# A graph layer's prologue in another order: weights, node blocks, splits and gathers rearranged

## The edit

`blocks_before` gives 3, 9 and 14 blocks for steps 0, 1 and 2 (before: 7, 11 and 16) and spreads the rest evenly; step -1 has none. SyncE loads node block 0, waits for W1, loads block 1, stores the table `same`, waits for W2, and only then loads blocks 2 and 3, `b2` (before on ScalarE's queue) and the tail. In the programs of ScalarE and VectorE all weight splits come ahead of the x splits, the degree scan goes behind group 0's splits, and the tail's statistics move to after step 0. TensorE computes the first quarter of `layer1` of group 0 ahead of group 1's transposes, and turns the degree table in step 0 in place of step -1. In steps 0 and 1 GpSimd issues all eight gathers within the first two quarters of the step.

```diff
--- before.py
+++ after.py
@@ -43,12 +43,14 @@
 HOLD = FILL_STEPS + 1
 ROWS_WITH_GATHERS = 168
 AHEAD = 3
-FIRST_BLOCKS = 7
+EARLY_BLOCKS = (3, 9, 14)
 
 
 def blocks_before(u):
 
-    return FIRST_BLOCKS + (BLOCKS - FIRST_BLOCKS) * u // FILL_STEPS
+    if u < 2:
+        return EARLY_BLOCKS[u]
+    return EARLY_BLOCKS[2] + (BLOCKS - EARLY_BLOCKS[2]) * (u - 2) // (FILL_STEPS - 2)
 
 
 def rows_before(u):
@@ -225,7 +227,7 @@
             if phase != "fill":
                 return []
             if u < 0:
-                return [(b, b % SLOTS, b // SLOTS) for b in range(AHEAD, FIRST_BLOCKS)]
+                return []
             return [(b, b % SLOTS, b // SLOTS) for b in range(blocks_before(u), blocks_before(u + 1))]
 
         def row_parts(u, phase):
@@ -279,11 +281,16 @@
             sp.dma_start(dst_int[0:1, 1:EROW + 2], dst[0:EROW + 1].rearrange("(q e) -> q e", q=1)).then_inc(dst_in, 16)
             sp.dma_start(dst_int[FULL:EROWS, 0:REST + 1],
                          dst[FULL * EROW - 1:EDGES].rearrange("(q e) -> q e", q=1)).then_inc(dst_in, 16)
-            for b in range(SLOTS - 1):
-                load_block((b, b, 0))
-            sp.dma_start(tail, x[BLOCKS * BLOCK:NODES, :].rearrange("(p r) f -> p r f", p=TAIL)).then_inc(tail_in, 16)
+            load_block((0, 0, 0))
+            sp.wait_ge(w1_in, 16)
+            load_block((1, 1, 0))
             sp.wait_ge(same_ready, 1)
             sp.dma_start(same_dram.rearrange("(q e) -> q e", e=EROW), same_bf[:, :]).then_inc(same_out, 16)
+            sp.wait_ge(w2_in, 16)
+            for b in range(2, SLOTS - 1):
+                load_block((b, b, 0))
+            sp.dma_start(b2_row[:, :], b2.partition_broadcast(P)).then_inc(b2_in, 16)
+            sp.dma_start(tail, x[BLOCKS * BLOCK:NODES, :].rearrange("(p r) f -> p r f", p=TAIL)).then_inc(tail_in, 16)
             for blk in ahead_blocks():
                 b = blk[0] + SLOTS - 1
                 store_block(blk)
@@ -377,8 +384,11 @@
                 if gathers:
                     gather_start(u + 2, par)
                 for c in range(HC):
-                    if gathers:
+                    if gathers and u > 1:
                         gather(u + 2, par, c)
+                    elif gathers and c < 2:
+                        gather(u + 2, par, 2 * c)
+                        gather(u + 2, par, 2 * c + 1)
                     if phase == "fill":
                         for blk in blocks[c]:
                             normalise_rows(before(blk))
@@ -408,7 +418,6 @@
             act.dma_start(w2_raw, W2.rearrange("(c p) n -> p c n", p=P)).then_inc(w2_in, 16)
             with nc.allow_non_contiguous_dma(reason="512 biases, once"):
                 act.dma_start(b1_col[:, :], b1.rearrange("(c p) -> p c", p=P)).then_inc(b1_in, 16)
-            act.dma_start(b2_row[:, :], b2.partition_broadcast(P)).then_inc(b2_in, 16)
 
             def root(blk):
                 b, slot, _ = blk
@@ -427,6 +436,9 @@
                 last.then_inc(n_act, 1)
 
             def normalise_tail():
+                act.wait_ge(tail_var, 1)
+                nc.scalar.activation(t_std[:, :], t_stats[:, :, 2], ACT.Sqrt, bias=eps[0:TAIL, :], scale=1.0 / FEAT)\
+                    .then_inc(tail_root, 1)
                 act.wait_ge(tail_ready, 1)
                 for n in range(NODE_ROWS):
                     last = nc.scalar.activation(tail[:, n], tail[:, n], ACT.Identity, bias=t_shift[:, n:n + 1],
@@ -468,19 +480,16 @@
             nc.scalar.activation(w1_hi[:, 2:4], w1_raw[:, 2:4], ACT.Copy).then_inc(w_hi, 1)
             act.wait_ge(w_diff, 1)
             nc.scalar.activation(w1_hi[:, 0:2], w1_raw[:, 0:2], ACT.Copy).then_inc(w_hi, 1)
+            act.wait_ge(w2_in, 16)
+            nc.scalar.activation(w2_hi[:, :, :], w2_raw, ACT.Copy).then_inc(w_hi, 1)
             split_x(0, 0, 0)
             split_x(0, 0, 1)
-            act.wait_ge(w2_in, 16)
-            nc.scalar.activation(w2_hi[:, :, :], w2_raw, ACT.Copy).then_inc(w_hi, 1)
             root((0, 0, 0))
             normalise_rows((0, 0, 0))
-            root((1, 1, 0))
             split_x(0, 0, 2)
             split_x(0, 0, 3)
+            root((1, 1, 0))
             normalise_rows((1, 1, 0))
-            act.wait_ge(tail_var, 1)
-            nc.scalar.activation(t_std[:, :], t_stats[:, :, 2], ACT.Sqrt, bias=eps[0:TAIL, :], scale=1.0 / FEAT)\
-                .then_inc(tail_root, 1)
             act.wait_ge(b1_in, 16)
 
             def step(u, par, phase):
@@ -595,12 +604,14 @@
                 if u == 1:
                     pe.wait_ge(cols_ready, 4)
                 for c in range(HC):
+                    if u == 0 and c != 1:
+                        layer1(u, par, c)
                     if live(u + 1) and c % 2 == 0:
                         turn_x(u + 1, 1 - par, c)
                         turn_x(u + 1, 1 - par, c + 1)
-                    if u < 0 and c == 1:
+                    if u == 0 and c == 1:
                         turn_table(3, deg_row)
-                    if live(u):
+                    if live(u) and (u > 0 or c == 1):
                         layer1(u, par, c)
                     if c < 2 and live(u - 1):
                         layer2(u - 1, 1 - par, c + 2)
@@ -691,37 +702,39 @@
             chained(nc.vector.tensor_copy(ends_same[:, :], l1[0:1, 0, 0:EROWS]))
             nc.vector.tensor_tensor_scan(carries[0:1, 1:EROWS + 1], ends_same[:, :], l1[0:1, 0, P:P + EROWS], 0.0,
                                          ALU.mult, ALU.add).then_inc(carry_ready, 1)
-            columns(2, put[:, :, :]).then_inc(cols_ready, 1)
             dve.wait_ge(w_hi, 1)
             nc.vector.tensor_tensor(w1_lo[:, 2:4], w1_raw[:, 2:4], w1_hi[:, 2:4].bitcast(F32), ALU.subtract)\
                 .then_inc(w_lo, 1)
+            dve.wait_ge(w_hi, 2)
+            nc.vector.tensor_tensor(w1_lo[:, 0:2], w1_raw[:, 0:2], w1_hi[:, 0:2].bitcast(F32), ALU.subtract)\
+                .then_inc(w_lo, 1)
+            columns(2, put[:, :, :]).then_inc(cols_ready, 1)
+            dve.wait_ge(w_hi, 3)
+            nc.vector.tensor_tensor(w2_lo[:, :, :], w2_raw, w2_hi[:, :, :].bitcast(F32), ALU.subtract).then_inc(w_lo, 1)
+            block_stats((0, 0, 0))
+            split_x(0, 0, 0)
+            split_x(0, 0, 1)
+            block_scale((0, 0, 0))
+            block_stats((1, 1, 0))
+            split_x(0, 0, 2)
+            split_x(0, 0, 3)
             dve.wait_ge(carry_turned, 1)
             chained(nc.vector.tensor_copy(carry[:, :], l1[0:EROWS, 1, 0:1]))
             nc.vector.tensor_tensor_scan(deg_row[:, :], same_row[:, :], ones_row[:, :], carry[:, 0:1],
                                          ALU.mult, ALU.add).then_inc(rows_ready, 1)
-            block_stats((0, 0, 0))
-            dve.wait_ge(w_hi, 2)
-            nc.vector.tensor_tensor(w1_lo[:, 0:2], w1_raw[:, 0:2], w1_hi[:, 0:2].bitcast(F32), ALU.subtract)\
-                .then_inc(w_lo, 1)
-            split_x(0, 0, 0)
-            split_x(0, 0, 1)
-            dve.wait_ge(w_hi, 3)
-            nc.vector.tensor_tensor(w2_lo[:, :, :], w2_raw, w2_hi[:, :, :].bitcast(F32), ALU.subtract).then_inc(w_lo, 1)
-            block_scale((0, 0, 0))
-            block_stats((1, 1, 0))
-            split_x(0, 0, 2)
-            split_x(0, 0, 3)
             block_scale((1, 1, 0))
             block_stats((2, 2, 0))
-            dve.wait_ge(tail_in, 16)
-            for n in range(0, NODE_ROWS, 2):
-                last = pair_stats(t_stats[:, n:n + 2], tail[:, n:n + 2])
-            last.then_inc(tail_var, 1)
-            dve.wait_ge(tail_root, 1)
-            nc.vector.reciprocal(t_rstd[:, :], t_std[:, :]).then_inc(tail_chain, 1)
-            dve.wait_ge(tail_chain, 1)
-            nc.vector.scalar_tensor_tensor(out=t_shift[:, :], in0=t_stats[:, :, 1], scalar=-1.0, in1=t_rstd[:, :],
-                                           op0=ALU.mult, op1=ALU.mult).then_inc(tail_ready, 1)
+
+            def tail_scale():
+                dve.wait_ge(tail_in, 16)
+                for n in range(0, NODE_ROWS, 2):
+                    last = pair_stats(t_stats[:, n:n + 2], tail[:, n:n + 2])
+                last.then_inc(tail_var, 1)
+                dve.wait_ge(tail_root, 1)
+                nc.vector.reciprocal(t_rstd[:, :], t_std[:, :]).then_inc(tail_chain, 1)
+                dve.wait_ge(tail_chain, 1)
+                nc.vector.scalar_tensor_tensor(out=t_shift[:, :], in0=t_stats[:, :, 1], scalar=-1.0, in1=t_rstd[:, :],
+                                               op0=ALU.mult, op1=ALU.mult).then_inc(tail_ready, 1)
 
             def add_residual(s, par):
                 dve.wait_ge(xi_in[par], landed(s, par, 16 * TILES))
@@ -835,6 +848,7 @@
                     edge_stats(u - 1, 1 - par)
 
             def finish_degrees():
+                tail_scale()
                 columns(3, inv_deg[:, :, :]).then_inc(cols_ready, 1)
                 dve.wait_ge(cols_ready, 4)
```

## The program it belongs to

```python
# x (50000, 256) f32; 25000 edges (src, dst), sorted by dst; W1 (512, 512); W2 (512, 256)
x_i, x_j = x[dst], x[src]
feat = concatenate([x_i, x_j - x_i], axis=-1)
h = relu(feat @ W1 + b1)
msg = h @ W2 + b2
agg = segment_sum(msg, dst, 50000) / (segment_sum(1, dst, 50000) + 1e-8)
out = layernorm(x + agg)          # over the 256 features, eps 1e-5, no scale or shift
```

## Where the time went without the edit

| | |
|---|---|
| time, median of 3 (lowest to highest) | 1003.05 us (1001.48 to 1004.5) |
| profiled execution: its time, its span | 1001.66 us, 999.8 us |
| TensorE matmul, busy | 944.1 us (94%) |
| VectorE, ScalarE, GpSimd, busy | 719.8, 629.3, 703.0 us |
| mean granted clock of TensorE | 0.983 |
| moved by DMA | 181.04 MB |

### Its profile

The page is one execution under the profiler, slowest core; times in us unless marked ns, Lnnn a source line. Parts: engine busy times, 40 slices in busy tenths (PEclk is TensorE's granted clock), DMA queues, the critical chain, the costliest instruction groups (busy, mean ns, idle before and its releaser), DMA issues.

```text
span 999.8 us, 14153 instructions
## 1 busy us (share of the span) xinstructions
PE 944.1 (94%) x4715; PEld 791.3 (79%) x4715; DVE 719.8 (72%) x1339; ACT 629.3 (63%) x1235; POOL 703.0 (70%) x711
## 2 busy tenths in 40 slices
PE   2599999999999999999999999999999999999991
PEld 1478888888888888878888888888888888888891
DVE  5669999989989999866566566666656656656553
ACT  3777787787777777765555555555555555555662
POOL 6557666666666666557777777777777777777764
PEclk9799999999999999999999999999999999999996
DMA  7999889989989989822222323332333333333321
GB/s 234 310 315 312 307 302 316 314 308 309 321 303 312 318 305 315 294 75 73 80 76 82 95 85 88 98 95 90 96 98 95 96 102 94 95 104 100 94 85 52
DMA packets 65557, 181.04 MB, mean 181 GB/s; under 512 B 14245, under 2 KB 22074, under 8 KB 65484
## 3 DMA queue, kind: packets, MB, share of 16 engines
q1 hardware_dynamic: 35416, 108.99, 30.5%
q0 software_dynamic: 28224, 69.34, 23.4%
q10 hardware_dynamic: 1844, 1.81, 0.6%
HBM read 110.91 MB, written 76.94 MB: 188 GB/s over the span
## 4 chain that ended last, share of the span: by engine, by line
PE 86%; DMA 3%; ACT 3%; DVE 2%; issue 2%; POOL 2%; POOLq 0%; ACTq 0%; DVEq 0%
PE l L559 17%; PE l L555 17%; PE l L557 17%; PE turn L545 8%; PE l L571 8%; PE l L569 8%; PE l L570 8%; PE l L587 4%; DMA xj<-in_x_dram,take 1%; POOL out_dram L352 1%; ACT node L425 1%; DMA xi<-in_x_dram,take 1%; ACT l L445 1%; DVE n_stats L659 1%; DMA node<-in_x_dram 1%
## 5 line engine op out<-in xcount | busy, mean ns | idle before, releaser
L555 PE MATMUL l<-xt_hi,w_hi 128*128 128x512 f32 (+1 forms) x784 | 315.3, 402 | 0.0
L559 PE MATMUL l<-xt_hi,w_lo 128*128 128x512 f32 (+1 forms) x784 | 307.2, 392 | 0.0
L557 PE MATMUL l<-xt_lo,w_hi 128*128 128x512 f32 (+1 forms) x784 | 306.3, 391 | 0.0
L444 ACT ACTIVATE h_hi<-l,b_col 128x512 fp32r<-128x512 f32 x196 | 134.3, 685 | 255.5 <-PE l L559 255.0
L737 DVE TENSOR_TENSOR h_lo<-l,h_hi 128x512 fp32r<-128x512 f32 x196 | 135.3, 690 | 182.5 <-ACT l L445 182.5
L352 POOL DMA_INDIRECT out_dram<-hold,put x196 | 202.6, 1033 | 64.0 <-issue 57.3
L345 POOL DMA_INDIRECT xj<-in_x_dram,take x196 | 208.1, 1061 | 53.8 <-issue 45.2
L345 POOL DMA_INDIRECT xi<-in_x_dram,take x196 | 191.5, 977 | 76.6 <-issue 43.7
L425 ACT ACTIVATE node<-node,n_shift,n_rstd 128x256 f32<-128x256 f32 x294 | 155.2, 594 | 46.9 <-DVE n_shift L673 46.9
L678 DVE TENSOR_TENSOR xt_lo<-turn,xt_hi 128x512 fp32r<-128x512 f32 x196 | 133.4, 681 | 57.4 <-ACT xt_hi L439 57.0
L559 PEld LDWEIGHTS l<-xt_hi,w_lo 128*128 128x128 f32 x784 | 148.1, 189 | 31.4
(11 more groups left out here) (76 smaller groups left out, 873.8 us busy)
## 6 DMA issues: line engine op xcount, KB each, us to landing
node<-in_x_dram SPq DMA_DIRECT2D x97, 512.0 KB, 6.3
out_dram<-node SPq DMA_DIRECT2D x97, 512.0 KB, 5.0
same<-same_dram SPq DMA_DIRECT2D x49, 128.0 KB, 3.3
xi<-in_x_dram,take POOLq DMA_INDIRECT x196, 3.0
xj<-in_x_dram,take POOLq DMA_INDIRECT x196, 3.7
out_dram<-hold,put POOLq DMA_INDIRECT x196, 2.4
hold<-in_L_gnn_W_dram ACTq DMA_DIRECT2D x1, 1024.0 KB, 11.6
hold<-in_L_gnn_W_dram ACTq DMA_DIRECT2D x1, 512.0 KB, 15.0
```

The costliest lines, as they stand in the source:

```text
L555: nc.tensor.matmul(l1[:, c % 2, cut], w1_hi[:, k, cols], xt_hi[:, par, k, cut], start=(k == 0), stop=False)
L557: nc.tensor.matmul(l1[:, c % 2, cut], w1_hi[:, k, cols], xt_lo[:, par, k, cut], start=False, stop=False)
L559: last = nc.tensor.matmul(l1[:, c % 2, cut], w1_lo[:, k, cols], xt_hi[:, par, k, cut], start=False, stop=(k == KC - 1))
```

## Measured

Change in run time: +0.25%.

| | before | changed |
|---|---|---|
| time, median (lowest to highest) | 1003.05 us (1001.48 to 1004.5) | 1005.95 us (1003.21 to 1007.07) |
| ratio to before, 95% interval | | 1.0025 (1.0017 to 1.0032) |
| profiled execution: its time, its span | 1001.66, 999.8 us | 1006.43, 1004.6 us |

What follows compares the result with a forecast made beforehand. TensorE, starved until 58 us and then busy 378.34 of 380 us, was taken as the bound, so start savings reach the end. Gains 5 + 4 + 2 + 1 = 12 us, less 1 to 2: 1003 - 10.5 = 992.5 us, between 986 and 1000.

Steps and rivals of the forecast that it cites:

- a start 12 us shorter: Up to group 1's first matmul: gains of 5 + 4 + 2 + 1 = 12 us, group 1 beginning near 47 us.
- what is given back: Later steps: two blocks fewer done by step 2, so 4.6 blocks a step instead of 4.5, costing 1 to 2 us.
- most of 2.2 us: TensorE's wait for the degree column: mostly freed by turning the column behind the first product, counted as 2 us.
- The first product: Group 0's first product on TensorE: begins at about 23 us instead of 28.61, a gain of 5 us.
- ScalarE's four blocks less two: Ahead of group 1's x splits: four blocks leave step -1, step 0 gets six instead of four; about 4 us gained.
- The clock: TensorE's clock, 0.50 of full speed in 40 to 45 us: recovers sooner, a gain of perhaps 1 us.
- The way to the other side: Early gathers queue behind step 0's six blocks, 18 fill steps each half a microsecond late; about 1003.5 us; slower 0.06.

## Review

### Why the prediction was wrong

It said 992.5 us, from a start 12 us shorter less 1 to 2 us in the later steps. Measured were 1005.95 us, 0.25% more than before.

**The main cause.** TensorE's program has, at the start of step 1, a wait for the degree column (`inv_deg`, by which the sums over edges are divided), which VectorE copies out only after all its work of step 0. Before the change that wait cost 2.2 us. The change ended TensorE's step 0 at 47.7 in place of 55.5 us, but the column was copied out by 57.4 us, before by 57.7, and the wait grew to 9.8 us. With that one wait moved to where the PSUM bank that it guards (a part of TensorE's result memory) is first written, two quarters later, the changed kernel took 1001.06 us and group 1 began at 52.34 in place of 59.11 us. The second cause, 3.3 us in the later steps, stands below under what is given back.

The number of blocks is not what kept the column at 57 us: nine blocks stand ahead of it in VectorE's program, before eleven. With the new block counts alone, in the kernel before, the column let TensorE go on at 53.63 us, and with the counts of before and all else changed at 58.31. So the rest of the change delays it. In the changed kernel's chain of waits block 7 waits for a slot that is stored and loaded again (38.04 to 50.48 us), and the tail's statistics, which were done by 31 us before, come last and take 1.9 us (55.18 to 57.10); how much each part costs was not separated by a run.

**The step that failed first** is the one that put the degree column down as a gain: "most of 2.2 us" was to be freed, because the column is turned behind the first product. That looked at when TensorE makes the column and not at when VectorE copies it out. It also broke the sum: the gains ahead of that wait were added up as if all of them arrived, while the end of the wait was VectorE's and moved by 0.3 us. The forecast took 2 us of gain where the trace has a wait 7.6 us longer, which took back nearly all of the 7.8 us by which step 0 ended sooner.

**The first product.** It was to begin near 23 us, for 5 us of gain; it began at 28.66 us. W1 did come early (8.85 us; 9 to 10 were said). But the gathers of x_i were to land 2 to 4 us sooner and landed 2.2 us later (19.98 for 17.80). The fourth of them was issued by 13.69 us, before by 11.92, and the node loads that had been ahead of the gathers were let go at 10.4 to 12.5 us, among them. With those loads held back until x_i had landed, x_i came 4.8 us sooner and the loads then ran beside the gathers of x_j; the product gained 0.65 us. That the product no longer stands behind the transposes of group 1 did come true, but was worth 1.6 us (27.01 to 28.61 before). And ScalarE still scaled block 0 between the second and third split, where the forecast counted nothing; with block 0 behind the splits the product began at 26.44 us.

**ScalarE's four blocks less two.** The term of about 4 us has a run close to it: with the new block counts alone, in the kernel before, group 1 was ready sooner and the start 4.1 us shorter. That the size agrees is in part luck: step 0 ended 6.2 us sooner there (49.39 for 55.55), and the degree wait, 4.2 us for 2.2, took 2.0 back. The same run loses 3.3 us later, for a net time that can't be told from before (ratio 1.0011, 0.9998 to 1.0024).

**The clock.** The forecast had about 1 us. The granted clock in 40 to 45 us rose from 0.50 to 1.00 of full speed, but the idle 9.8 us behind it brought it down again (0.65 in 50 to 60 us, 0.84 in 60 to 70), so nothing was left at group 1: its matmuls start 0.43 us apart until 63.1 us (in the kernel before until 62.0) and 0.23 us apart from then on.

**What is given back** was forecast at 1 to 2 us and measured 3.3. That later steps would carry more than VectorE has room for was right; the size was not, and the busy share (338 of 380 us) hid how little room there was. In VectorE's timeline of the changed kernel, the last split of x in steps 5, 6 and 7:

```profile
154.81 0.69 DVE L689 TENSOR_TENSOR xt_lo<-turn,xt_hi 128x512 fp32r<-128x512 f32 x1 [0.32 <-ACT xt_hi L451]
...
174.73 0.69 DVE L689 TENSOR_TENSOR xt_lo<-turn,xt_hi 128x512 fp32r<-128x512 f32 x1 [0.29 <-ACT xt_hi L451]
...
192.66 0.69 DVE L689 TENSOR_TENSOR xt_lo<-turn,xt_hi 128x512 fp32r<-128x512 f32 x1 [0.28 <-ACT xt_hi L451]
```

A step of five blocks took VectorE, with its waits for ScalarE, 19.92 us (174.73 - 154.81), one of four 17.93, and a step of TensorE 19.03 (190.34 - 171.31 in the kernel before). Four and five in turn, as before, average 18.93 and fit. The new counts put 83 blocks into 18 steps, eleven of five and seven of four: 19.15 us on average, an estimate from these two steps, or 2.1 us too much in all. The new counts are 4, 5, 4, 5, 5, 4, 5, 4, 5, 5 and so on, and behind each pair of fives TensorE waits for a split, as here in step 7:

```profile
174.43 0.60 PE L554 MATMUL turn<-ident,xi 128*128 128x128 f32 x4
175.48 0.66 PE L554 MATMUL turn<-ident,xi 128*128 128x128 f32 x4 [0.45 <-DVE xt_lo L689]
```

From the first of these transposes to the next product it took 1.47 us (174.43 to 175.90), in the kernel before 0.80 (173.57 to 174.37). There are four such pairs (steps 5 and 6, 10 and 11, 15 and 16, 18 and 19) and four slips, of 0.8 to 0.9 us each. With the counts of before in the changed kernel all four were gone.

**The way to the other side** that the prediction named (gathers queueing behind step 0's blocks, each fill step late by half a microsecond) gave 1003.5 us; its own sum is short, as 18 times half a microsecond is 9 us and not the 12 it gave back. That 1003.5 lies nearer to the measured time than the forecast is luck. Fill steps do fall behind, though four of them and for VectorE's work; the DMA engines were hardly busier there (share 0.89 for 0.88). The larger loss, the degree wait, was not among its rivals.

Two things stay open, as no run has them: the kernel before with the degree wait moved, which by its wait of 2.2 us could come to about the 1001 us of the changed kernel with the wait moved, and a kernel with the wait moved and with counts of four and five in turn, which needs 16 blocks ahead of step 2 again.

### What to carry to other kernels

When a change lets one engine finish a stage sooner, go through every wait at the start of its next stage, and ask of each releaser where in its own in-order program it stands after the change; a 2 us wait in the profile before became one of 9.8 us here. Put a wait that guards a buffer at the first write to that buffer. A gain ahead of a wait arrives only if the wait's end moves too. And where a helper engine needs nearly a whole step of the bottleneck (18.93 of 19.03 us), count its time for each step, waits included, before giving it more: its busy share (338 of 380 us) looked like room, and 4.6 blocks a step in place of 4.5 no longer fitted, least of all with two heavy steps in a row.

### What the runs showed of the hardware

VectorE's operations on two SBUF tensors took longer beside GpSimd's addition of two SBUF tensors, and ended with it or shortly after. In the changed kernel the degree scan took 3.24 us (28.61 to 31.85) beside an addition from 28.91 to 31.30 us, and 0.75 us in the kernel before; when the scan was moved away, the operation on four elements in each partition that then stood there took 1.53 us (29.45 to 30.98, the addition's end being 30.95) where it takes 0.16 elsewhere. The Trainium skill, page "SBUF — State Buffer", section "🔬 SBUF: two separate sides", says that the two engines share a port pair as "an **exclusive lock**, not a bandwidth split"; both runs agree with that. The scan, though, is recorded as starting 0.30 us ahead of the addition.

The issue of a gather on GpSimd, 0.95 us as a rule, took 1.47, 1.69, 1.61 and 2.03 us in the kernel before, each time beside one of VectorE's 1.2 us subtractions in the weight splits (at 14.14, 16.15, 19.32 and 21.65 us), and 2.49 us in the changed kernel, where several of those follow one another. In the kernel before the excess is each time 0.12 to 0.13 us less than what was left of the subtraction when the issue began (0.52 for 0.65, 0.74 for 0.86, 0.66 for 0.79, 1.08 for 1.21 us). With the new block counts alone, in the kernel before, an issue and a subtraction are both recorded as starting at 21.36 us, and that issue took 0.95. With the node loads of the start held back the long issue still took 2.40 us, so those loads are not its cause. That the subtractions cause it fits all these rows, but was not isolated by a run.
